# Transposes behind groups of sums, a packed last block in layer 1, column tiles in layer 3, fewer far sums on VectorE

## What was changed

`by_vector` gives VectorE the far steps with `b % 6 == 3` instead of those with `t == 3`, beside the first ones of each chunk, which stay. From step 42 of the first chunk on, a group of transposes is put to a step in which a group of sums ends, right behind those sums, one per group of sums. The last block of layer 1 is packed to 28 rows (12 pairs, 16 dense), and held four times, at partitions 0, 32, 64 and 96; each of the four output blocks takes its copy, ahead of its other blocks. ScalarE writes the sums to a part of `h1`, and twelve transfers per chunk bring them to the four copies. In layer 3 the 512 columns become four column tiles of 128, with weights padded to 32 columns, of which one is used. The host's packing of `w1` and `w3` follows this.

```diff
     k, t = FAR[b]
-    return (k <= 8 if c == 0 else b < 7) or t == 3
+    return (k <= 8 if c == 0 else b < 7) or b % 6 == 3
...
+LAST_ROWS = 2 * (2 * NR - LAST_Z)
...
+def _transposes():
+
+
+    at = {}
+    for c in range(CHUNKS):
+        if c == 0:
+            first = [k * (k - 1) // 2 + k // 4 for k in range(KP)]
+            wanted = [(0, 0, 0), (0, 0, 1)] + [(first[k] + max(0, k - 2), 0, k + 1) for k in range(1, 9)]
+            wanted += [(42 + 8 * (k - 10), 0, k) for k in range(10, KP)]
+        else:
+            wanted = [(4 + 5 * (k - TWICE) if k < 13 else 30 + 8 * (k - 13), c, k) for k in range(TWICE, KP)]
+        if c + 1 < CHUNKS:
+            wanted += [(126 + 8 * k if c == 0 else 100 + 10 * k, c + 1, k) for k in range(TWICE)]
+        ends = sorted(due(c, end - 1) for _, end in GROUPS)
+        for n, tc, tk in wanted:
+            free = [e for e in ends if e >= n and (c, e) not in at]
+            needed = NEAR_AT[tc][min(r for r in range(NR) if tk in STEPS[r])] if tc == c else NS
+            if (c > 0 or n >= 42) and free[0] <= needed - 8:
+                n = free[0]
+            at.setdefault((c, n), []).append((tc, tk))
+    return at
+
+
+TURNED = _transposes()
+
+
 def transposes_before(c, n):
-
-    out = []
-    if c == 0:
-        first = [k * (k - 1) // 2 + k // 4 for k in range(KP)]
-        if n == 0:
-            out += [(0, 0), (0, 1)]
-        for k in range(1, 9):
-            if n == first[k] + max(0, k - 2):
-                out.append((0, k + 1))
-        out += [(0, k) for k in range(10, KP) if n == 42 + 8 * (k - 10)]
-    else:
-        out += [(c, k) for k in range(TWICE, KP) if n == (4 + 5 * (k - TWICE) if k < 13 else 32 + 8 * (k - 13))]
-    if c + 1 < CHUNKS:
-        out += [(c + 1, k) for k in range(TWICE) if n == (126 + 8 * k if c == 0 else 100 + 10 * k)]
-    return out
+    return TURNED.get((c, n), [])
...
-        z_last = sb("z_last", [P, CHUNKS, B])
+        z_pack = sb("z_pack", [P, CHUNKS, B])
...
-        w3_sb = sb("w3_sb", [P, H2 // P])
+        w3_sb = sb("w3_sb", [P, H2 // P, 32])
...
-        y_sb = h1[0:1, 0, :]
+        y_sb = h1[:, 0, 0:P]
+        z_last = h1[:, H1 // P - 1, :]
...
-            sp.dma_start(z_last[96:96 + DENSE, :, :], dense_t.rearrange("d (c b) -> d c b", b=B))\
-              .then_inc(dense_in, 16)
+            for m in range(H1 // P):
+                sp.dma_start(z_pack[32 * m + LAST_ROWS:32 * m + LAST_ROWS + DENSE, :, :],
+                             dense_t.rearrange("d (c b) -> d c b", b=B)).then_inc(dense_in, 16)
...
+            def pack(c):
+                sp.wait_ge(z_ready, (c + 1) * NZ)
+                for m in range(H1 // P):
+                    for grp in range(3):
+                        to = 32 * m + grp * LAST_ROWS // 3
+                        sp.dma_start(z_pack[to:to + LAST_ROWS // 3, c, :],
+                                     z_last[32 * grp:32 * grp + LAST_ROWS // 3, :]).then_inc(packed, 16)
+
             for c in range(CHUNKS):
                 for n, (kind, i) in enumerate(ORDER[c]):
+                    if c > 0 and n == 2:
+                        pack(c - 1)
...
+            pack(CHUNKS - 1)
...
-                    nc.scalar.copy(z_last[0:96, c, :], z_ps[0:96, :]).then_inc(z_ready, 1)
+                    nc.scalar.copy(z_last[0:96, :], z_ps[0:96, :]).then_inc(z_ready, 1)
...
-                nc.scalar.copy(y_sb, piece_bank(c, PIECES - 1)[0:1, :]).then_inc(layer_sb, 1)
+                nc.scalar.copy(y_sb, piece_bank(c, PIECES - 1)[:, 0:P]).then_inc(layer_sb, 1)
                 act.wait_ge(layer_sb, (c + 1) * PIECES)
-                act.dma_start(y[:, c * B:(c + 1) * B], y_sb).then_inc(y_out, 16)
+                act.dma_start(y[:, c * B:(c + 1) * B].rearrange("o (t b) -> (o t) b", b=P), y_sb[0:P:32, :])\
+                   .then_inc(y_out, 16)
...
                 pe.wait_ge(layers_in, 80)
-                pe.wait_ge(dense_in, 16)
+                pe.wait_ge(dense_in, 16 * (H1 // P))
                 pe.wait_ge(z_ready, (c + 1) * NZ)
                 pe.wait_ge(far_ready, c + 1)
+                pe.wait_ge(packed, 16 * 3 * (H1 // P) * (c + 1))
+                wait_slot(PIECE_SLOT[c, 0])
+                wait_slot(PIECE_SLOT[c, 2])
                 for m in range(H1 // P):
-                    if m % 2 == 0:
-                        wait_slot(PIECE_SLOT[c, m])
+                    rows_used = slice(32 * m, 32 * m + LAST_ROWS + DENSE)
+                    nc.tensor.matmul(piece_bank(c, m), w1_sb[rows_used, NZALL - 1, m * P:(m + 1) * P],
+                                     z_pack[rows_used, c, :], start=True, stop=False)
+                for m in range(H1 // P):
                     for j in range(NZALL - 1):
-                        nc.tensor.matmul(piece_bank(c, m), w1_sb[:, j, m * P:(m + 1) * P], z[:, j, :],
-                                         start=(j == 0), stop=False)
-                    rows_used = 96 + DENSE
-                    nc.tensor.matmul(piece_bank(c, m), w1_sb[0:rows_used, NZALL - 1, m * P:(m + 1) * P],
-                                     z_last[0:rows_used, c, :], start=False, stop=True).then_inc(layer_ps, 1)
+                        last = nc.tensor.matmul(piece_bank(c, m), w1_sb[:, j, m * P:(m + 1) * P], z[:, j, :],
+                                                start=False, stop=(j == NZALL - 2))
+                    last.then_inc(layer_ps, 1)
...
-                    last = nc.tensor.matmul(piece_bank(c, PIECES - 1)[0:1, :], w3_sb[:, j:j + 1], h2[:, j, :],
-                                            start=(j == 0), stop=(j == H2 // P - 1))
+                    for t in range(ROWT):
+                        last = nc.tensor.matmul(piece_bank(c, PIECES - 1)[32 * t:32 * t + 32, 0:P], w3_sb[:, j, :],
+                                                h2[:, j, t * P:(t + 1) * P], start=(j == 0), stop=(j == H2 // P - 1))
```

More of the change, by code:

```diff
@@ L211, in build @@
         dense_in = sem("dense_in")
+        packed = sem("packed")
         y_out = sem("y_out")
@@ L639 @@
     w1 = np.zeros((NZALL * P, H1), a["W_top1"].dtype)
-    def w1_block(block):
-        return block if block < NZ - 1 else NZALL - 1
+    last = np.zeros((32, H1), w1.dtype)
+    last[LAST_ROWS:LAST_ROWS + DENSE] = a["W_top1"][FIELDS * (FIELDS - 1) // 2:]
     for r, (k, m) in enumerate(STEPS):
@@ L651 @@
                 blk, grp, s = z_place(2 * r + h)
-                w1[w1_block(blk) * P + 32 * grp + 2 * s + half] = a["W_top1"][pair]
+                if blk < NZ - 1:
+                    w1[blk * P + 32 * grp + 2 * s + half] = a["W_top1"][pair]
+                else:
+                    last[grp * LAST_ROWS // 3 + 2 * s + half] = a["W_top1"][pair]
     for k in range(NEAR, KP):
@@ L659 @@
                 w1[(NZ - 1) * P + (k - NEAR) * 2 * NF + h * NF + i] = a["W_top1"][pair]
-    at = (NZALL - 1) * P + 96
-    w1[at:at + DENSE] = a["W_top1"][FIELDS * (FIELDS - 1) // 2:]
+    for m in range(H1 // P):
+        w1[(NZALL - 1) * P + 32 * m:(NZALL - 1) * P + 32 * (m + 1)] = last
+    w3 = np.zeros((P, H2 // P, 32), a["W_top3"].dtype)
+    w3[:, :, 0] = a["W_top3"].reshape(-1, P).T
     def by_partition(x):
@@ L674 @@
         "b2": np.ascontiguousarray(a["b_top2"].reshape(-1, P).T),
-        "w3": np.ascontiguousarray(a["W_top3"].reshape(-1, P).T),
+        "w3": w3,
     }
```

## What the kernel has to compute

```python
e = jnp.stack([tbl_f[ids[:, f]] for f in range(40)], axis=1)   # 2048 x 40 x 64
p, q = e[:, rowidx], e[:, colidx]                              # all 780 pairs i < j
z = jnp.einsum('bie,fie,bif->bi', p, param, q)                 # 2048 x 780
h = jnp.concatenate([z, dense_ctx], axis=1)                    # 2048 x 796
h = jnp.maximum(h @ W_top1 + b_top1, 0.0)                      # 796 -> 512
h = jnp.maximum(h @ W_top2 + b_top2, 0.0)                      # 512 -> 256
y = h @ W_top3                                                 # 256 -> 1
```

## Where the time went without the edit

| what | before |
|---|---|
| the profiled execution, its own time | 1284.77 us |
| its span | 1282.6 us |
| PE busy | 1200.2 us (94%) |
| DVE busy | 1004.8 us (78%) |
| ACT busy | 741.8 us (58%) |
| POOL busy | 604.8 us (47%) |
| chain of waits by engine | PE 83%, DVE 7%, issue 5%, POOL 4% |
| stretch 975 to 1240 us: PE, DVE, ACT busy | 258.91, 234.61, 182.10 us |
| gather of rows, issue to landing (median) | 2.4 us |
| granted TensorE clock, share of full | 0.995 |

### Its profile

How to read it: one execution, slowest core, us unless ns; L and a number is a source line. 1 busy time by engine, 2 the same in 40 slices (tenths; PEclk the granted TensorE clock), 3 DMA queues, 4 the chain that set the end, 5 groups by cost and what they waited for, 6 DMA issues and landing times.

```text
span 1282.6 us, 20245 instructions
## 1 busy us (share of the span) xinstructions
PE 1200.2 (94%) x5952; PEld 418.2 (33%) x5952; DVE 1004.8 (78%) x880; ACT 741.8 (58%) x5301; POOL 604.8 (47%) x646
## 2 busy tenths in 40 slices
PE   0568999999999999999999999999999999999999
PEld 0222333333343333333343333333334333333333
DVE  0299998888827899998935989899971989999970
ACT  0102986755411887988522488798821288797741
POOL 7777777777726777425125777705322720000000
PEclk9889999999999999999999999999999999999999
DMA  6122333232302323222201322312211221111000
GB/s 200 27 68 60 77 77 76 69 77 72 79 25 56 77 77 76 66 59 51 74 25 41 77 77 76 77 52 76 66 41 25 57 59 51 50 58 50 18 1 0
DMA packets 42437, 77.56 MB, mean 60 GB/s; under 512 B 14916, under 2 KB 14916, under 8 KB 42184
## 3 DMA queue, kind: packets, MB, share of 16 engines
q1 hardware_dynamic: 21840, 55.26, 14.3%
q0 software_dynamic: 20480, 21.01, 8.4%
q10 hardware_dynamic: 8, 0.01, 0.0%
HBM read 76.22 MB, written 0.01 MB: 59 GB/s over the span
## 4 chain that ended last, share of the span: by engine, by line
PE 83%; DVE 7%; issue 5%; POOL 4%; DMA 0%; ACT 0%; DVEq 0%
PE t_ps L525 33%; PE z_ps L551 18%; PE t_ps L539 16%; PE t_ps L575 6%; DVE product L448 3%; PE x_ps L502 3%; POOL near_rows L310 2%; PE t_ps L587 2%; DVE far_product L463 2%; POOL rows L314 2%; DVE zb L472 2%; PE t_ps L518 1%; PE t_ps L578 1%; PE t_ps L526 1%; PE t_ps L595 1%
## 5 line engine op out<-in xcount | busy, mean ns | idle before, releaser
L448 DVE TENSOR_TENSOR product<-t_ps,q 128x1024 f32<-128x1024 f32 x504 | 600.8, 1217 | 142.4 <-PE t_ps L526 141.1
L353 ACT ACTIVATE far_product<-far_product 128x64 f32<-128x64 f32 x2544 | 608.8, 242 | 139.7 <-DVE far_product L463 139.5
L314 POOL DMA_INDIRECT rows<-tbl,ids_sb x512 | 483.2, 944 | 389.8 <-PE x_ps L502 239.0
L525 PE MATMUL t_ps<-q,w 64*128 64x512 f32 x1008 | 521.3, 620 | 19.7 <-DVE product L448 12.3
L526 PE MATMUL t_ps<-q,w 64*128 64x512 f32 x1008 | 523.0, 622 | 0.0
L353 ACT ACTIVATION_READ_ACCUMULATOR far_product<-far_product 128x1 f32 x2544 | 478.4, 188 | 0.0
L463 DVE TENSOR_TENSOR far_product<-t_ps,near_rows 128x1024 f32<-128x1024 f32 x256 | 310.9, 1215 | 86.8 <-PE t_ps L540 86.8
L539 PE MATMUL t_ps<-wf,q 64*128 64x512 f32 x512 | 273.4, 616 | 10.7 <-DVE product L448 5.8
L540 PE MATMUL t_ps<-wf,q 64*128 64x512 f32 x512 | 274.1, 617 | 0.0
L525 PEld LDWEIGHTS t_ps<-q,w 64*128 64x128 f32 x1008 | 167.0, 187 | 315.5 <-issue 168.7
L551 PE MATMUL z_ps<-product,ones 128*32 128x512 f32 x2096 | 259.0, 599 | 0.0
(11 more groups left out here) (39 smaller groups left out, 326.8 us busy)
## 6 DMA issues: line engine op xcount, KB each, us to landing
w<-w_steps SPq DMA_DIRECT2D x68, 512.0 KB
wf<-w_far SPq DMA_DIRECT2D x64, 256.0 KB, 2.7
rows<-tbl,ids_sb POOLq DMA_INDIRECT x512, 2.4
near_rows<-tbl,ids_sb POOLq DMA_INDIRECT x128, 2.5
w_sb<-w SPq DMA_DIRECT2D x1, 1792.0 KB, 9.8
w_sb<-w SPq DMA_DIRECT2D x1, 512.0 KB, 10.3
ids_sb<-ids SPq DMA_DIRECT2D x1, 240.0 KB, 8.8
z_last<-dense_t SPq DMA_DIRECT2D x1, 128.0 KB, 9.3
```

Source lines behind the costliest of these rows:

```text
L314: nc.gpsimd.indirect_dma_start(rows[:, s, t, h * E:(h + 1) * E], None, tables[f], bass.IndirectOffsetOnAxis(idx, axis=0)).then_inc(rows_in ...
L353: last = nc.scalar.activation(products[:, j, :], products[:, j, :], ACT.Copy, accum_out=sums[:, j:j + 1])
L448: nc.vector.tensor_tensor(product[:, count % R_SLOTS, :, :], t_ps[:, SLOT_OF[c, n] % T_SLOTS, :, :], by, ALU.mult)\
L525: nc.tensor.matmul(out[:, 0, :], ws[0:64, :], x[0:64], start=True, stop=True)
```

## Expected

The prediction took TensorE to bound the kernel, with VectorE close behind between the layers. Its terms, 11 + 5 + 10 - 2 = 24 us off a span of 1282.6 us, gave 1259 us, range 1247 to 1271.

## Measured

The edit cost 0.64% of the run time.

The changed kernel takes 1292.14 us (median of 4 runs, 1290.94 to 1293.38), the kernel before 1283.97 us on the same chip: a ratio of 1.0064, 95% interval [1.0047, 1.0081]. It became slower by about 8 us, where 25 us less were forecast.

A forecast was written before the change was run, and what follows sets the result against it.

The forecast's parts named there:

- change of tile shape: Transposes right behind a group of sums: one change falls away, about 0.2 us for some 70 groups, 14 us.
- fewer reductions on VectorE: Far sums: VectorE loses 18 of 97 reductions, 22 us; with the transposes' gain, only 10 us let through.
- the end of the last chunk: Layer 1's start there: a transfer of about 2.4 us behind the copy of the sums delays it some 2 us.
- the tiles of layers 1 and 3: Side-by-side tiles: layer 1's last matmul about 11 us less, layer 3 5 us less, both on TensorE's path.
- TensorE sets the time: Whole kernel: TensorE busy 1200.2 of 1282.6 us, 83% of the chain of waits; VectorE close behind between layers.
- ScalarE as the next bound: Far stretch: ScalarE keeps far products and row copies waiting, 15 us per chunk, about 1300 us; slower had chance 0.04.

## Looking back

### Why the prediction was wrong

The main cause is the place of the transposes. It was forecast that TensorE saves a change of tile shape where transposes follow directly on a group of sums, 0.2 us for each of some 70 groups: 14 us, of which, together with the gain of fewer reductions on VectorE, 10 us were let through. Put alone into the kernel before, the new places cost 15.0 us (1298.50 against 1283.46 us); taken out of the changed kernel they give 14.0 us back (1278.17 against 1292.14 us). Moved only two steps behind the sums, they leave the changed kernel at 1271.86 us, 20.3 us faster. With the new places alone VectorE had the same work, and its waits for TensorE's products grew by 14.0 us (227.9 to 241.9 us). The second cause is the end of the last chunk, 8.1 us; fewer reductions gave 6.7 us back, and the tiles of layers 1 and 3 about 7 us.

In what follows a step is one product: TensorE multiplies into one of three slots of PSUM, and VectorE multiplies the result by the other field. A cycle is the time from one group of sums to the next.

- The step that failed is "TensorE sets the time", and with it that a saving on TensorE right behind the sums shortens the kernel. Between the layers neither TensorE nor VectorE sets the pace by itself. VectorE works one step each 1.13 us, TensorE multiplies one in about 0.9 us and waits for one of three PSUM slots; only while TensorE sums does VectorE catch up and run dry, for 0.91 us in one cycle that was read. Work of TensorE among the products falls into time in which it is ahead; work right behind the sums is added to VectorE's dry time. In one cycle of the changed kernel that was 1.50 us, against 0.91 + 0.15 us with the transposes two steps later. TensorE's share of 94% busy hid this: records that overlap cover its short waits.
- The saved change of tile shape was sized too high as well. From the start of a group of sums to the next product the trace shows 1.85 us without transposes and 2.44 us with them (567.84 to 570.28): 0.59 us. In the midst of products a group costs 0.67 us, since the passes around it start 1.11 us apart and others 0.44 us. The saving is 0.08 us, not 0.2. That there is such a cost fits the Trainium skill, "TensorEngine Tiling (Array Packing)", Key Properties, by which a change of the tiling mode drains TensorE; the trace agrees, since the pass next to a change starts about 0.1 us late (562.22 behind 561.69, thus 0.53 us, against 0.43 us between other passes). The forecast's own figures gave less than 0.2 too: 0.67 us less 0.4 us for the transposes themselves leaves 0.27 us for two changes. And 13 of the 69 groups stood behind sums already, so that only 56 came to stand there.
- Fewer reductions on VectorE: the 18 were priced at 22 us and, with the transposes, let through as 10 us. Giving them back to VectorE in the changed kernel costs 6.7 us (1298.79 us). The direction was right. In one stretch of 217 us, with the transposes at their old steps, VectorE had 5.8 us less work and the stretch got 2.0 us shorter: the rest became idle time of VectorE.
- ScalarE as the next bound: estimated at 205 us of work in 215, measured at 197 in 222. (The estimate is no reading of one stretch: the 182 us of ScalarE's work that the forecast names belong to 265 us, not to 215.) Relieved of 18 steps' sums, which went back to VectorE, it left the kernel 6.7 us slower, so it did not hold the kernel back.
- The end of the last chunk: forecast as one transfer of about 2.4 us, 2 us in all. The twelve transfers go out of one queue 0.62 us apart, TensorE waited 8.7 us, and its granted clock fell to 0.50. With the packed block moved behind the others in the last chunk alone the kernel took 1284.00 us: 8.1 us, four times the size forecast. The Trainium skill, "DMA: Bandwidth & Descriptors", Anatomy of one DMA, gives a fixed cost of about 2 us for a transfer that GpSimd issues; these are issued by SyncE, and the trace shows about as much for the last of them (its issue starts at 1254.05, TensorE goes on at 1256.29). The 6.9 us ahead of it are the issues of the other eleven.
- The tiles of layers 1 and 3 were forecast at 16 us less. In TensorE's busy time they save 15.6 us (10.9 and 4.7). About 7 us reached the end: the slowdown of 8.2 us less 14.0 us for the transposes, less 8.1 us for the transfers, plus 6.7 us for the reductions leaves -7.2 us. This rest is worked out, not measured by itself. A second way agrees: the kernel with the new places alone (1.0116 of the kernel before) and the changed kernel with VectorE's old share (1.0114) differ in nothing but the tiles and their transfers, and by 0.3 us (each has an interval of about 2 us to either side). So the gain of the tiles and the cost of the transfers nearly cancel, and the transfers cost 8.1 us. Part of the difference to 15.6 us is seen as a new wait: the packed block waits 1.5 us for a slot, since both pairs of slots are now asked for ahead of layer 1. Layer 3 also waits 3.2 us for VectorE where it waited 0.9 us, but that belongs to the places of the transposes: with the new places alone it is 3.2 us as well, and with the old ones in the changed kernel 0.9 us. What took the rest is not shown.

What stays open: why two steps behind the sums is 6.3 us better than the old places (1271.86 against 1278.17 us). Of the 80 groups 13 stood right behind sums there, and most others one to six steps behind them. Counted by the starts of TensorE's steps, the stretches from step 24 to step 186 differ by only 1.0 us over all four chunks; 4.6 us lie between step 186 of one chunk and step 24 of the next, where the layers run. Why is not shown.

### What to carry to other kernels

When two engines feed each other through a few buffers, ask of each piece of work on the faster one when its partner runs dry: extra work belongs where the partner has a full queue, not right behind the stretch that starves it, even if it costs a little more there. A high busy share of overlapping records is no proof that an engine is the bound; compare the spacing of its starts with the other engine's pace. And a transfer split into many is priced by its issues in a row, above all at the end, where nothing covers them; do first what does not need it.

### What the runs showed of the hardware

- Twelve small transfers (8 KB each, from SBUF to SBUF) on one queue took 7.43 us to issue, 0.62 us each.
- While TensorE stood idle for 8.7 us its granted clock fell: it was 0.77 on average from 1247 to 1256.3 us, and 0.50, the lower of its two levels (1.2 and 2.4 GHz), from 1256.3 to 1258.3 us, 0.53 over the next 4.2 us, and 1.00 from 1262.5 us on. The eight packed records took 2.09 us at 0.50, against 1.14 us in the other chunks.
- Four 28-row matmuls in row tiles, 512 columns each, took 1.14 us together, little more than the 1.02 us that one 112-row matmul took before.
